# A chain of attentions, a convolution, a spectral filter and a recurrence on one core: pair sums in the last attention, differences in the recurrence, an earlier opening, and extra products on TensorE

### Which function is being tuned?

```python
x = x + _L0_conv_ref(_gn(x), ...)     # attention in a 7x7 neighbourhood, 4 heads of 32
x = x + _L1_conv_ref(_gn(x), ...)     # 3x3 convolution with kernels mixed per image
t = _to_tokens(x)
t = t + _L2_attn_ref(_ln_t(t), ...)   # gated attention with positions
t = t + _L2_ffn_ref(_ln_t(t), ...)    # spectral filters
t = t + _L3_attn_ref(_ln_t(t), ...)
t = t + _L3_ffn_ref(_ln_t(t), ...)
...
# _L3_attn_ref, q and k normalized along the tokens, 4 heads of 32, 1024 tokens
sim = jnp.einsum('bihd,bjhd->bhij', q, k) * SCALE
attn = jax.nn.softmax(sim, axis=-1)
out = jnp.einsum('bhij,bjhd->bhid', attn, v)
...
# _L3_ffn_ref: a recurrence over the 1024 tokens
def step(yt, wx_t):
    yt = jax.nn.sigmoid(wx_t + yt @ Vt)
    return (yt, yt)
```

### What does the change do?

The last attention: `p3` has eight buffers instead of four, VectorE adds the exponentials of two steps (`s3`), and TensorE multiplies that sum with ones once for two steps; only the last two steps are still multiplied one by one. The copy out of PSUM and the division are split in two parts. The recurrence: the first full round is as before, and stays in its PSUM bank; each of the five after it adds to that bank the product of V with the difference of the last two iterates (`dl`), in the shorter precision, and VectorE makes the difference. The result is added and stored by halves as soon as the last round is done, beside the check; where the serial loop is needed, the store is repeated after it. The opening: the biases of q and k are made within the group norm's statistics, the key table `bt0` is made by GpSimd alone, and `bias0` is made within the first steps. ScalarE uses Sqrt and Sigmoid once ahead of need. `busy` issues products of 128x128 with 128x256 that nobody reads: 7 after the first group statistics, 5 and 3 around the last output product of the first attention, 5 and 9 in the convolution stage ahead of and behind the mixing of its kernels, and 3 for each half of each of the four layer norms. Some ordering semaphores of VectorE are replaced by others of the same meaning, which the diff leaves out.

```diff
@@ -73,6 +73,7 @@
 RING = 4
+P3 = 8
 S0 = 6
@@ -290,7 +291,8 @@
         v3 = l4("v3", [P, B, NB, P])
-        p3 = [l4(f"p3_{i}", [P, N]) for i in range(4)]
+        p3 = [l4(f"p3_{i}", [P, N]) for i in range(P3)]
+        s3 = l4("s3", [P, 2, 2, N])
         oe3 = l4("oe3", [P, N])
@@ -313,7 +315,9 @@
         dif = l5("dif", [P, N])
-        cnt = l5("cnt", [P, 2])
+        dl = [l5(f"dl{i}", [P, N + 1], F32R) for i in range(2)]
+        sum5 = l5("sum5", [P, N])
+        cnt = l5("cnt", [P, 4])
         again5 = l5("again5", [1, 1], I32)
@@ -512,9 +516,10 @@
-            sp.wait_ge(S("st"), STAGES)
-            sp.dma_start(img(out), st[:, :]).then_inc(S("store"), 16)
-            sp.wait_ge(S("store"), 16)
+            for a, c in enumerate(HALVES):
+                sp.wait_ge(S("rn_out"), a + 1)
+                sp.dma_start(img(out)[:, c], sum5[:, c]).then_inc(S("store"), 16)
+            sp.wait_ge(S("store"), 32)
@@ -529,7 +534,7 @@
                 n = QRYS0[j][1] - QRYS0[j][0]
-                for h in range(2, HEADS):
+                for h in range(HEADS):
                     nc.gpsimd.tensor_tensor(bt0[:, h, PAT_K[j]:PAT_K[j] + n, :], mask0[:, PAT_Q_ROWS + PAT_K[j]:PAT_Q_ROWS + PAT_K[j] + n, :],
@@ -560,6 +565,11 @@
+            def busy(o, n):
+                for _ in range(n):
+                    mm(o[:, 0:2 * P], K("ident"), cst[:, 0:2 * P], start=True, stop=True)
             def group_stats(n, pairs):
@@ -568,6 +578,7 @@
             group_stats(0, K("pair"))
+            busy(pp[2], 7)
@@ -688,7 +699,10 @@
                     l0_y(e)
+            pe.wait_ge(S("l0_out"), 2 * LAST0 + 2)
+            busy(pp[3][:, HALF:N], 5)
             l0_y(LAST0)
+            busy(pp[3][:, HALF:N], 3)
@@ -704,6 +719,7 @@
                 i.then_inc(S("l1_agg"), 1)
+            busy(pp[3][:, HALF:N], 9)
             pe.wait_ge(S("l1_taps"), 1)
@@ -976,6 +993,17 @@
             l3_scores(1)
+            def l3_sums(j):
+                if j % (NB // 2) == 0 and j:
+                    pe.wait_ge(S("l3_oe"), 2 * (j // (NB // 2)))
+                for h in range(HEADS):
+                    if h % 2 == 0:
+                        pe.wait_ge(S("l3_add"), 2 * j + h // 2 + 1)
+                    i = mm(pp[2][D3 * h:D3 * h + D3, HALF:N], one3[:, :], s3[:, j % 2, h // 2, h % 2 * HALF:h % 2 * HALF + HALF],
+                           start=(j % (NB // 2) == 0), stop=(j % (NB // 2) == NB // 2 - 1))
+                i.then_inc(S("l3_sum"), 1)
             for u in range(len(Q3) // 2):
@@ -985,14 +1013,19 @@
                 if k == 0 and u:
-                    pe.wait_ge(S("l3_oe"), u // NB)
-                for o, one in ((0, False), (HALF, True)):
-                    for h in range(HEADS):
-                        w = one3[:, :] if one else v3[:, b, k, D3 * h:D3 * h + D3]
-                        i = mm(pp[2][D3 * h:D3 * h + D3, o:o + HALF], w, p3[(2 * u + h // 2) % 4][:, h % 2 * HALF:h % 2 * HALF + HALF],
-                               start=(k == 0), stop=(k == NB - 1))
+                    pe.wait_ge(S("l3_oe"), 2 * (u // NB) - 1)
+                for h in range(HEADS):
+                    i = mm(pp[2][D3 * h:D3 * h + D3, 0:HALF], v3[:, b, k, D3 * h:D3 * h + D3], p3[(2 * u + h // 2) % P3][:, h % 2 * HALF:h % 2 * HALF + HALF],
+                           start=(k == 0), stop=(k == NB - 1))
                 i.then_inc(S("l3_pv"), 1)
+                if k % 2 == 0 and u:
+                    l3_sums(u // 2 - 1)
+            for k in range(2):
+                for h in range(HEADS):
+                    i = mm(pp[2][D3 * h:D3 * h + D3, HALF:N], one3[:, :], p3[(len(Q3) - 4 + 2 * k + h // 2) % P3][:, h % 2 * HALF:h % 2 * HALF + HALF],
+                           start=False, stop=(k == 1))
+            i.then_inc(S("l3_sum"), 1)
@@ -1042,10 +1075,10 @@
-            for n in range(ROUGH + FULL):
+            for n in range(ROUGH + 1):
                 for c in range(2):
                     o = pp[2 + n % 2][:, c * HALF:(c + 1) * HALF]
-                    if n >= ROUGH:
+                    if n == ROUGH:
                         mm(o, idr[:, :], wxl[:, c * HALF:(c + 1) * HALF], start=True, stop=False)
@@ -1054,8 +1087,13 @@
                     i.then_inc(S("rn_p"), 1)
+            for n in range(ROUGH + 1, ROUGH + FULL):
+                for c in range(2):
+                    pe.wait_ge(S("rn_d"), 2 * (n - ROUGH - 1) + c + 1)
+                    mm(pp[2 + ROUGH % 2][:, c * HALF:(c + 1) * HALF], vtr[:, :], dl[n % 2][:, c * HALF:(c + 1) * HALF], start=False, stop=True,
+                       skip_group_check=True).then_inc(S("rn_p"), 1)
             pe.wait_ge(S("rn_cnt"), 1)
-            mm(pp[0][0:1, 0:1], cnt[:, 0:1], one5[:, :], start=True, stop=True).then_inc(S("rn_sum"), 1)
+            mm(pp[0][0:1, 0:1], cnt[:, 3:4], one5[:, :], start=True, stop=True).then_inc(S("rn_sum"), 1)
@@ -1080,11 +1118,12 @@
             act.wait_ge(S("eps"), 1)
+            A_(tiny[:, 43:44], tiny[:, 40:41], ACT.Sqrt)
             group_stats(0)
...
             act.wait_ge(S("ld_w0"), 16)
-            act.wait_ge(S("w_scale"), 1)
+            act.wait_ge(S("w_scale"), 2)
             act.wait_ge(S("l0_mem"), 2)
@@ -1104,8 +1143,6 @@
                 else:
-                    if x == MADE0[0]:
-                        act.wait_ge(S("w_scale"), 2)
                     A_(k0[:, b, a, mirror(c * HALF, (c + 1) * HALF)] if kind == "k" else q0[:, b, a, c * HALF:(c + 1) * HALF], slot0(x), ACT.Identity, bias=bqk0[:, "qk".index(kind), a:a + 1]).then_inc(S("l0_ev"), 1)
@@ -1128,7 +1165,7 @@
                 act.wait_ge(S("l0_pv"), next(g for g in HALF_END if HALF_END[g] == e) - LAG0)
-                act.wait_ge(S("l0_bt"), 10)
+                act.wait_ge(S("l0_bt"), 5 * HEADS)
                 if e >= 2:
@@ -1303,9 +1340,10 @@
                 act.wait_ge(S("l3_s"), p + 1)
-                if p >= 4:
-                    act.wait_ge(S("l3_pv"), p // 2 - 1)
-                A_(p3[p % 4][:, :], ring[p % 2][:, :], ACT.Exp).then_inc(S("l3_exp"), 1)
+                if p >= P3:
+                    act.wait_ge(S("l3_pv"), (p - P3) // 2 + 1)
+                    act.wait_ge(S("l3_add"), 2 * ((p - P3) // 4) + p % 2 + 1)
+                A_(p3[p % P3][:, :], ring[p % 2][:, :], ACT.Exp).then_inc(S("l3_exp"), 1)
                 if p % 2 and p // 2 - 1 in STEP3:
@@ -1323,6 +1361,7 @@
             group_stats(2)
+            A_(tiny[:, 43:44], tiny[:, 40:41], ACT.Sigmoid)
             act.wait_ge(S("rn_zero"), 2)
@@ -1333,12 +1372,16 @@
                     y = yr if n + 1 < ROUGH else yf
-                    A_(y[(n + 1) % 2][:, 1 + c * HALF:1 + (c + 1) * HALF], pp[2 + n % 2][:, c * HALF:(c + 1) * HALF], ACT.Sigmoid).then_inc(S("rn_y"), 1)
+                    A_(y[(n + 1) % 2][:, 1 + c * HALF:1 + (c + 1) * HALF], pp[2 + min(n, ROUGH) % 2][:, c * HALF:(c + 1) * HALF], ACT.Sigmoid).then_inc(S("rn_y"), 1)
             act.wait_ge(S("rn_flag"), 1)
...
                     A_(yf[LASTY][:, bass.ds(t + 1, 1)], pp[2][:, 0:1], ACT.Sigmoid, bias=xn[:, bass.ds(t, 1)]).then_inc(S("rn_step"), 1)
+                act.wait_ge(S("rn_out"), 3)
+                act.wait_ge(S("store"), 32)
+                act.dma_start(img(out), sum5[:, :]).then_inc(S("store"), 16)
+                act.wait_ge(S("store"), 48)
             act.end_ifs()
@@ -1351,6 +1394,17 @@
                 dve.wait_ge(S("dve_link"), done[0])
+            def qk_bias():
+                dve.wait_ge(S("ld_vec"), 32)
+                link(nv.tensor_copy(bqk0[:, 1, :], K("krow").broadcast_to([P, 2])))
+                for h in range(2):
+                    r = slice(C * h, C * h + D0)
+                    nv.tensor_scalar(bqk0[r, 0, :], vec[r, VEC["bq0"][0] + h:VEC["bq0"][1]:2], float(D0) ** -0.5, None, ALU.mult)
+                    last = nv.tensor_copy(bqk0[r, 1, :], vec[r, VEC["bk0"][0] + h:VEC["bk0"][1]:2])
+                last.then_inc(S("w_scale"), 1)
+                dve.wait_ge(S("w_scale"), 1)
@@ -1363,9 +1417,12 @@
                                         op0=ALU.mult, op1=ALU.add).then_inc(S("gn_e"), 1)
+                if n == 0:
+                    qk_bias()
                 dve.wait_ge(S("gn_std"), n + 1)
...
+            link(nv.memset(bqk0[:, 0, :], 0.0))
             link(nv.memset(tiny[:, 40:41], EPS))
@@ -1387,7 +1444,7 @@
                 nv.tensor_scalar(xn[:, c], xc[:, c], tiny[:, 10:11], V("gnb"), ALU.mult, ALU.add).then_inc(S("xn"), 1)
-            dve.wait_ge(S("w_scale"), 1)
+            dve.wait_ge(S("w_scale"), 2)
             dve.wait_ge(S("w_hi"), 1)
@@ -1400,28 +1457,16 @@
             stack_lo(0)
-            link(nv.memset(bqk0[:, 0, :], 0.0))
-            link(nv.tensor_copy(bqk0[:, 1, :], K("krow").broadcast_to([P, 2])))
-            for h in range(2):
-                r = slice(C * h, C * h + D0)
-                link(nv.tensor_scalar(bqk0[r, 0, :], vec[r, VEC["bq0"][0] + h:VEC["bq0"][1]:2], float(D0) ** -0.5, None, ALU.mult))
```

(106 more changed lines are left out.)

### Where does the old version spend its time?

The page is one execution under the profiler, slowest core; times in us unless marked ns, Lnnn a source line. Parts: engine busy times, 40 slices in busy tenths (PEclk is TensorE's granted clock), DMA queues, the critical chain, the costliest instruction groups (busy, mean ns, idle before and its releaser), DMA issues.

```text
span 755.6 us, 9532 instructions
## 1 busy us (share of the span) xinstructions
PE 631.1 (84%) x3870; PEld 417.4 (55%) x3870; DVE 343.1 (45%) x642; ACT 339.6 (45%) x530; POOL 28.0 (4%) x28
## 2 busy tenths in 40 slices
PE   2999996495976898999899999999677999994394
PEld 2655543252464444446799999999553433331252
DVE  5955887684037233225544444441564353204503
ACT  2356444210025888982433333330275675661262
POOL 1900000100010000000000000000000000000000
PEclk9679999598866999996799999999897999997587
DMA  8030000582040000000001111110000000000000
GB/s 290 5 122 2 1 1 1 244 280 96 0 165 0 0 1 0 1 1 1 0 30 56 56 57 57 56 29 1 1 0 1 1 1 1 1 1 3 0 1 28
DMA packets 9841, 30.08 MB, mean 40 GB/s; under 512 B 1728, under 2 KB 2496, under 8 KB 9536
## 3 DMA queue, kind: packets, MB, share of 16 engines
q1 hardware_dynamic: 8784, 28.11, 10.7%
q10 hardware_dynamic: 1008, 1.30, 0.6%
HBM read 28.88 MB, written 0.52 MB: 39 GB/s over the span
## 4 chain that ended last, share of the span: by engine, by line
PE 71%; DVE 17%; ACT 7%; issue 4%; DMA 2%; DVEq 0%; ACTq 0%
PE pp L914 9%; PE pp L907 8%; PE pp L993 7%; PE pp L975 4%; PE pp L704 4%; PE pp L775 3%; PE pp L712 2%; PE pp L878 2%; PE pp L782 2%; PE pp L605 2%; PE pp L879 2%; PE pp L626 2%; DVE q L1759 2%; PE pp L651 2%; PE pp L765 2%
## 5 line engine op out<-in xcount | busy, mean ns | idle before, releaser
L1308 ACT ACTIVATE p<-pp 128x1024 f32<-128x1024 f32 x64 | 62.0, 1021 | 38.6 <-PE pp L975 38.6
L1701 DVE TENSOR_TENSOR wbl<-pp,wbh 128x512 fp32r<-128x512 f32 x64 | 39.8, 683 | 82.4 <-ACT wbh L1267 82.4
L1267 ACT ACTIVATE wbh<-pp 128x512 fp32r<-128x512 f32 x64 | 33.4, 601 | 93.2 <-PE pp L879 93.1
L975 PE MATMUL pp<-q,k 128*128 128x512 f32 x128 | 40.1, 436 | 6.9 <-DVE k L1759 6.7
L1213 ACT ACTIVATE g<-pp 128x1024 f32<-128x1024 f32 (+3 forms) x48 | 39.3, 819 | 13.8 <-PE pp L775 8.5
L914 PE MATMUL pp<-wbh,tzh 128*128 128x256 f32 (+1 forms) x192 | 43.2, 279 | 0.0
L914 PE MATMUL pp<-wbl,tzh 128*128 128x256 f32 (+1 forms) x192 | 43.2, 279 | 0.0
L559 PE MATMUL pp<-xst,wl 128*128 128x512 f32 x68 | 34.9, 514 | 9.5 <-DVE one L1728 3.8
L975 PEld LDWEIGHTS pp<-q,k 128*128 128x128 f32 x128 | 22.3, 196 | 36.5 <-ACT p L1308 19.0
L914 PE MATMUL pp<-wbh,tzl 128*128 128x256 f32 (+1 forms) x192 | 42.4, 275 | 0.0
L1660 DVE TENSOR_TENSOR g<-g,cst 128x256 f32<-128x256 f32 x32 | 13.5, 426 | 63.0 <-ACT g L1221 62.9
(11 more groups left out here) (318 smaller groups left out, 1361.1 us busy)
## 6 DMA issues: line engine op xcount, KB each, us to landing
spec<-in_spec SPq DMA_DIRECT2D x16, 576.0 KB, 5.0
mraw<-in_mix SPq DMA_DIRECT2D x1, 4480.0 KB, 13.3
tz<-in_phi SPq DMA_DIRECT2D x16, 256.5 KB, 3.6
tz<-in_phi SPq DMA_DIRECT2D x16, 256.0 KB, 3.1
wraw<-in_proj SPq DMA_DIRECT2D x1, 1312.0 KB, 14.1
cst<-in_cst SPq DMA_DIRECT2D x1, 971.5 KB, 11.5
relp<-in_posw SPq DMA_DIRECT2D x1, 960.0 KB, 4.5
mask<-in_mask ACTq DMA_DIRECT2D x1, 736.0 KB, 9.8
```

Of the source, the lines that this page charges most:

```text
L975: i = mm(ring[p % 2][:, h * HALF:(h + 1) * HALF], k3[:, g, k * P:k * P + P], q3[:, g, a * HALF:(a + 1) * HALF], start=True, stop=True)
L1308: A_(p3[p % 4][:, :], ring[p % 2][:, :], ACT.Exp).then_inc(S("l3_exp"), 1)
L1701: nv.tensor_tensor(wbl[kc % 2][:, n, :, :, :].rearrange("p n a k e -> p (n a k e)"), banks[q % 4], wbh[kc % 2][:, n, :, :, :].bitcast(F32) ...
```

### How fast was the old version?

| what | us |
|---|---|
| median of three runs | 756.5 |
| the profiled execution's own time | 757.39 |
| its span in the profile | 755.6 |
| TensorE busy | 631.1 (84% of the span) |
| VectorE busy | 343.1 (45%) |
| ScalarE busy | 339.6 (45%) |
| mean granted clock of TensorE, share of full speed | 0.889 |
| share of TensorE in the chain that ended last | 71% |
| exponentials of the last attention, 64 of 128x1024 on ScalarE | 62.0, 1.021 each |
| products with v and with ones there, 256 each | 34.1 and 33.4 |
| one sigmoid of 128x512 in the recurrence | 0.61 |
| subtraction of 128x1024 in its check | 1.24 |

### Faster or slower?

Faster: a run takes 3.3% less time than it did.

| | before | after |
|---|---|---|
| median, us | 757.36 (4 runs, 755.07 to 758.79) | 732.26 (4 runs, 728.12 to 737.19) |
| ratio, after to before | | 0.9673, 95% interval 0.9638 to 0.9707 |
| span of the profiled execution, us | 755.6 | 735.4 |
| mean granted clock there | 0.889 | 0.886 |

The change makes the kernel 25.1 us faster (757.36 - 732.26). The profiled execution of after is the slowest of its four: their spans were 735.4, 732.3, 728.6 and 726.2 us at mean clocks of 0.886, 0.891, 0.899 and 0.904. The two traces therefore differ by 20.2 us, not by 25.1.

The account below looks back on a forecast made before the run. The kernel was taken as one serial chain of stages, with TensorE setting the last attention's pace. Gains of 12.5 + 3.5 + 1.2 + 5.5 + 5 + 5 - 3 = 29.7 us gave 727 us, range 717 to 738.

Parts of the forecast that it names:

- opening: Start of kernel: 2.9 us of bias work moves into a wait, rest of key table goes VectorE to GpSimd; 5 us.
- last attention, pair sums: Last attention: ones products once per two steps save 0.46 us a step, 14 us; 12.5 us after VectorE's adds and reciprocal interfere.
- rounds of the recurrence: Recurrence: five of six rounds become short product, sigmoid and subtraction, about 1.9 us a round instead of 2.64; 3.5 us.
- early table load: Ahead of the recurrence: the table load goes from the path; 1.2 us.
- store ahead of the check: End of kernel: the store, released at 752.6 of 755.6 us, no longer waits for the check; 5.5 us.
- clock by the extra products, less their cost: Stages starting at half clock, long convolution included: busy TensorE wins 5 us; products between layer norm halves cost 3 us.

### Why the prediction held as a whole and missed in most of its terms

727 us was forecast for the kernel, between 717 and 738, and 732.26 us measured, 25.1 us less than before; the forecast was 29.7 us less. Below, "before" and "after" are the kernels before and after the change, and the output product is the last product of an attention, with its output weights. The terms, one by one:

| term | forecast | measured |
|---|---|---|
| opening | 5 | 10.0 in the time when it is put back; 4.5 at about the same clock |
| last attention, pair sums | 12.5 | 8.6 in the stage (9.1 beside the old attention put back, and 5.4 of these given back behind it) |
| rounds of the recurrence | 3.5 | 2.7 |
| early table load | 1.2 | 0.3 at most, within the rounds |
| store ahead of the check | 5.5 | 5.3 |
| clock by the extra products, less their cost | 5 - 3 | -1, within the noise |

**The main cause of the 25 us is work taken off the one chain that the kernel is.** Two traces at nearly the same mean clock (0.889 before, 0.886 after) are 20.2 us apart: 5.0 us in the first attention with its opening, 8.6 us in the last attention less 2.9 us given back behind it, 8.0 us in the rounds of the recurrence and the end, and 1.5 us in the stages between. The medians are 4.9 us further apart, because the other three executions of after were shorter, at clocks of 0.891 to 0.904. With one part undone at a time, the kernel took 10.0 us more with the old opening (742.31 us), 4.1 us more with the old recurrence and end, where the trace shows 8.0, 2.5 us more with the old last attention, and 1.1 us less without the extra products. Together these are 15.5 us, less than 25.1. The kernels with the old attention or recurrence ran at mean clocks of 0.896 to 0.913, after at 0.886 to 0.904: undoing a part went with another clock in stages that it doesn't touch, and that hides some of what the part is worth.

**The opening was mis-sized, 5 us for 10.0.** The forecast had bias work of 2.9 us moved into a wait and a part of a table moved from VectorE to GpSimd. The work was about right. At about the same clock (a mean of 0.66 between 20 and 50 us) the first attention's last output product started at 133.6 us with the old opening and at 129.1 us with the new one, 4.5 us. Within this lies a piece that the forecast didn't count: the early square root takes a table load of 1.28 us out of the chain, and the normalization of x starts at 11.15 us instead of 12.01. What was missed is the clock. One execution with the new opening never fell to half there; it is of a kernel that differs from after only in the last attention, where VectorE's adds were left out. It had that product at 120.8 us, 8.3 us earlier with the same instructions. The old opening met a low clock each time it was seen: 0.60 and 0.66 in two traces, and the four executions of the kernel with it lie within 741.61 to 743.69 us at mean clocks of 0.881 to 0.887. With the new opening, clocks of 0.66, 0.72, 0.77, 0.94, 0.94 and 1.00 were seen in that stretch in six kernels, one execution each, and the four executions of after spread from 728.12 to 737.19 us at 0.904 to 0.886. The products added to the opening don't seem to be what does it: the kernel without them had 0.94, and the old opening with them 0.66. So of the 10.0 us about 4.5 are removed work, and the other 5.5 are put down to the clock by these traces, not by an experiment on it; which property of the new order lets the clock stay up wasn't isolated. The Trainium skill, "TensorE: Matmul & The Clock Gate", Part 1, says that the chip's watch on the engine's activity is free-running and doesn't reset when a kernel starts, so that the same kernel meets the clock at another point from run to run. The spread of after's four executions fits with that; no run here shows it.

**The last attention: 12.5 us forecast, 8.6 us measured in the stage (104.0 to 95.4 us).** The forecast had 14 us from half of the products with ones, less 1.5 us because VectorE's adds and its reciprocal come into the way "now and then". These 1.5 us are the step that was too small. The adds of VectorE in after, and TensorE's wait for them:

```profile
L1813 DVE TENSOR_TENSOR s<-p,p x30: 1214/1219/1226, 575.4 to 657.6; 128x1024 f32<-128x1024 f32 x30
...
  PEld pp L1004: 3.7, 6
```

The direct wait is 3.7 us, but the chain runs through VectorE from 597.6 us on, for the adds, the reciprocal and the low parts of q and k stand behind each other there, and TensorE's next projections and scores wait for those. With VectorE's adds left out the stage took 91.1 us, 4.3 us less. Of these 1.1 us were there before the first add, in the first 6 us, at a clock of 0.69 instead of 0.50; the other 3.2 us came where the queue stands. So VectorE took about 3.2 us and not 1.5. In steady state, a step gained 0.34 and not 0.46 us: two steps take 5.28 us, with the adds and without, where the forecast has 5.04; the eight products with v alone take 0.99 us where sixteen took 1.85, and every second group of score products takes 1.30 instead of 1.12 us. TensorE's weight loads for the scores wait 23.8 us for exponentials in all, 19.0 us before: with less of its own work between, TensorE comes closer to ScalarE's pace. Both losses, 3.2 us and 0.12 us in each of 32 steps, would leave 7 of the 14 us, and beside the old attention put back, at the same clock in its first 6 us (0.50), the stage gained 9.1 us. The other 2 us are the later division's doing, as far as the chains show; no run isolates it. With the old attention put back, the copy, the reciprocal and the multiplication (1.24, 3.36 and 0.70 us) stood in the chain at the place where after has its queue.

**And what the attention gained was partly given back**, which the forecast hadn't. From the last score product to the first product of the rounds, four kernels with the pair sums as they are in after took 45.0 to 45.3 us, the two without VectorE's adds 39.9 and 40.2 us, and before, without extra products, 42.4 us. The difference lies behind the output product. From that product to the first one of the rounds the instructions are the same, but for the extra products and the early table load that one kernel each lacks, and it took 30.7 to 30.8 us in the four and 26.0 and 26.1 us in the two. The output product took 3.68 us, half clock, in after and with the old attention alike; the products of the layer norm that spread the inverse deviations took 3.79 us in after and 2.06 us with the old attention, and the clock over the two stretches was 0.59 and 0.50 against 0.73 and 0.78. This is part of why putting the attention back costs only 2.5 us in the time. What lets the clock come back in the layer norm in one order and not in the other stays open. With 18 more products in TensorE's wait behind the attention the stretch took 42.0 us: the output product ran at full clock (1.94 us), but the products that spread the deviations still took 3.79 us. So filling the wait takes out 3.3 us, most of it in the output product, which runs at half clock behind the old attention too; the rest of the layer norm stays as it was. That kernel took 724.07 us, 8.2 us less than after; its trace had gained 12.2 us on that of after before it came to the added products, so what is beyond the 3.3 us can't be put down to them.

**The extra products: the forecast was 2 us net, 5 won less 3 lost; measured, nothing.** Without any of them the kernel took 731.12 us. That is 1.1 us less than with them, within the noise. Neither size had been worked out from a row. In the traces they won 2.0 us between the first attention and the end of the convolution, where 5 us had been counted; the two stretches around the gated attention, which hold layer norms, were 1.8 us longer with them, and the gated attention itself 0.8 us. Behind the last layer norm the clock was at 0.50 for 13 us with the products (693 to 706 us in after) and without them (686 to 699 us), so they didn't hold it up there.

**The rounds: 3.5 us forecast, 2.7 measured.** Five rounds were to take 1.9 us instead of 2.64 (which is 3.7 us; the sum has 3.5). The chain of product, sigmoid and subtraction was right, its length was not: 2.21 us instead of 1.9. The sigmoid took 0.61 us as forecast and the subtraction 0.70 instead of 0.62, but the product takes 0.81 us from the second such round on, at a granted clock of 0.50 (722 to 729 us), and 0.51 us in the first, at 1.00 (719 to 722 us). The full rounds of the old recurrence, in which TensorE never stopped, ran at 1.00.

**The early table load: 1.2 us forecast, at most 0.3.** The load was hardly on the path. The chain ahead of the rounds, in before and in after:

```profile
717.05 1.24 DVE wxl L1820
...
718.33 0.79 PE pp L1050
```

```profile
703.73 0.95 ACT wxh L1368
704.78 1.24 DVE wxl L1885
...
706.06 0.80 PE pp L1083
```

TensorE waits for the low part of the input on VectorE in both. In before the load ran beside that, from 717.0 to 718.3 us, and the first sigmoid behind it, for which TensorE waited 0.3 us; in after the first sigmoid starts at 704.6 us, and nothing waits for it. These 0.3 us are within the 2.7 us of the rounds. The Trainium skill, "ScalarE: Activation LUTs", What ACT_TABLE_LOAD costs, gives about 1283 ns for the load, and the traces agree (1283 ns for the exponential's); it is the place, not the size, that was wrong.

**The store ahead of the check: 5.5 us forecast, 5.3 measured**, from 11.0 to 5.7 us behind the last sigmoid.

The opening gave 5 us more than forecast; the attention and its give-back 9 us less, the extra products 3, the table about 1 and the rounds 0.8 us less. These sizes were taken in different ways, by time and by trace, and don't add up to the missing 4.6 us. That the total came so near is in part luck: the 5 us that the opening gave beyond its forecast came with a clock that the forecast didn't have there, and they made up for about a third of what the other terms fell short.

### What carries over to other kernels?

Work that moves from the engine that sets the pace to another one is free only where that engine's queue is short in that very phase: look for its other duties there, not for its share of the whole span. In this chain of short stages a change went with another granted clock in stages that it never touched, so judge a part by its own stretch in the trace as well as by the time of the kernel with it undone, and take a profiled execution's place among its siblings into account. Ahead of a move off the path (a table load), see in the chain which wait ends last there.

### What did the runs show of the hardware?

- The same instructions of the first attention ended 8.3 us apart (120.8 and 129.1 us). The difference seen is the granted clock: a mean of 1.00 between 20 and 50 us in one execution, and 0.66 in the other.
- Products that nobody reads held the clock up across a wait that they filled: of the 9.7 us wait behind the last attention 18 of them filled 8 us and kept it at 1.00, where it had fallen to 0.50, and the output product behind took 1.94 us instead of 3.68. Eight us further, in a layer norm with gaps of its own, the clock was at 0.50 again.
- TensorE's clock fell to 0.50 in rounds of one product of 128x128 on 128x512 each 2.21 us (722 to 729 us), and stayed at 1.00 in rounds in which it never stopped.
- Eight narrow products of 128x32 on 128x512 took 0.99 us alone and sixteen took 1.85 us, at a clock of 1.00.
